# An attention and FFN block on one core: VectorE reads each projection before it takes the maxima of the half step

## The diff under test

In each half step VectorE's read of the projection of the half step ahead of it is moved from behind the maxima, the joining of maxima and the small operations of the output stage to the place in front of the maxima. The other engines' streams are as they were.

```diff
                         if front and (s, place) == (1, 0) and not (isinstance(t, int) and t == -1):
                             front_stats(t + 5)
+                        u = plan.read.get((s, 0) if place else (s - 1, 1))
+                        if u in numbers:
+                            x_reader(*u, numbers[u] % ring(maxima), t + 5, t + 1, c, f)
                         if len(m) > place:
                             reduce_piece(t + 1, m[place])
...
                             dve.wait_ge(c_ohi, c + 1)
                             minus_hi(oT[1][:], oc, oT[0][:]).then_inc(c_olo, 1)
 
-                        u = plan.read.get((s, 0) if place else (s - 1, 1))
-                        if u in numbers:
-                            x_reader(*u, numbers[u] % ring(maxima), t + 5, t + 1, c, f)
                         if front and (s, place) == (1, 1) and not (isinstance(t, int) and t == -1):
                             front_ln(t + 5)
```

## What the kernel has to compute

```python
def attn(x):
    q, k, v = (heads(x @ W.T) for W in (Wq, Wk, Wv))      # 16 heads of 16
    scores = einsum('bhqd,bhkd->bhqk', q, k) / sqrt(16)
    a = softmax(where(causal, scores, -inf))
    return merge(einsum('bhqk,bhkd->bhqd', a, v)) @ Wo.T + bo

def ffn(x):
    hidden = silu(x @ W1.T) * (x @ W3.T)                  # width 1024
    return fwht(hidden) @ W2.T                            # fwht along the width

x = x + layernorm(attn(layernorm(x)))
x = x + layernorm(ffn(layernorm(x)))
```

## Baseline

| | |
|---|---|
| time, median of 3 (lowest to highest) | 1107.11 us (1105.69 to 1111.27) |
| profiled execution: time, span | 1111.88 us, 1110.2 us |
| granted TensorE clock, mean | 0.933 |
| busy: PE, weight load | 927.0 us (83%), 619.3 us (56%) |
| busy: DVE | 676.6 us (61%) |
| busy: ACT | 529.6 us (48%) |
| busy: POOL | 310.0 us (28%) |
| chain that ended last: PE, DVE, ACT, DMA, SP queue | 50%, 14%, 13%, 10%, 6% |

### One profiled run, no edit

The page is one execution under the profiler, slowest core; times in us unless marked ns, Lnnn a source line. Parts: engine busy times, 40 slices in busy tenths (PEclk is TensorE's granted clock), DMA queues, the critical chain, the costliest instruction groups (busy, mean ns, idle before and its releaser), DMA issues.

```text
span 1110.2 us, 18845 instructions
## 1 busy us (share of the span) xinstructions
PE 927.0 (83%) x6928; PEld 619.3 (56%) x6928; DVE 676.6 (61%) x1719; ACT 529.6 (48%) x909; POOL 310.0 (28%) x526
## 2 busy tenths in 40 slices
PE   2779887888888989898989889888989898868786
PEld 2644443433446566665656665555556565558786
DVE  6347667566586666776676666575666673236563
ACT  2212645546464545464546445455545455533433
POOL 0062122031122232323232322233232323224333
PEclk9965989889799999999999999998999999989999
DMA  4535223322232222322313232212030202011110
GB/s 130 201 110 184 97 78 105 106 63 99 78 117 84 77 78 83 99 85 78 106 50 121 62 102 72 65 30 78 25 92 26 87 31 69 20 50 40 40 40 20
DMA packets 79133, 88.21 MB, mean 79 GB/s; under 512 B 12609, under 2 KB 61378, under 8 KB 79042
## 3 DMA queue, kind: packets, MB, share of 16 engines
q1 hardware_dynamic: 79042, 87.02, 24.4%
HBM read 48.45 MB, written 38.01 MB: 78 GB/s over the span
## 4 chain that ended last, share of the span: by engine, by line
PE 50%; DVE 14%; ACT 13%; DMA 10%; SPq 6%; issue 6%; POOL 1%; POOLq 0%; ACTq 0%; DVEq 0%
PE XMp L479 16%; PE Sp L582 9%; ACT Pt L747 9%; PE Vp L599 8%; PE XMp L561 6%; PE XMp L547 6%; DVE m L888 5%; DMA r_scratch<-dr 4%; DMA oT_hi<-r_scratch 3%; PE XMp L571 2%; SPq L349 2%; ACT work L738 2%; DVE work L878 2%; DVE st L816 2%; DVE hw L875 1%
## 5 line engine op out<-in xcount | busy, mean ns | idle before, releaser
L888 DVE TENSOR_REDUCE m<-XMp 128x1 f32<-128x512 f32 (+3 forms) x768 | 388.4, 551 | 271.1 <-PE XMp L571 174.4
L747 ACT ACTIVATE Pt<-Sp 128x1024 f32<-128x1024 f32 (+3 forms) x384 | 309.6, 806 | 173.9 <-PE Sp L582 172.2
L582 PE MATMUL Sp<-Qs,Ks 50*128 50x512 f32 (+3 forms) x768 | 177.9, 459 | 69.9 <-ACT Pt L747 69.1
L582 PEld LDWEIGHTS Sp<-Qs,Ks 50*128 50x128 f32 x768 | 74.9, 191 | 229.2 <-ACT Pt L747 167.6
L561 PE MATMUL XMp<-Ks,Qs 48*128 48x512 f32 (+3 forms) x768 | 170.8, 381 | 28.7 <-DVE m L888 20.3
L599 PE MATMUL Vp<-Pt,Vg 128*32 128x512 f32 (+3 forms) x1536 | 177.0, 522 | 1.2 <-POOL Pt L1007 1.2
L479 PE MATMUL XMp<-nT_hi,w_hi 128*128 128x256 f32 x512 | 113.9, 305 | 27.6 <-DVE work L878 21.3
L1014 POOL TENSOR_TENSOR hh_lo<-work,hh_hi 128x256 fp32r<-128x256 f32 x128 | 93.6, 732 | 142.2 <-ACT hh_hi L687 142.0
L1004 POOL TENSOR_TENSOR spare_p<-spare_p 1x1 f32<-1x1 f32 x128 | 24.3, 190 | 378.6 <-ACT Pt L747 378.6
L561 PEld LDWEIGHTS XMp<-Ks,Qs 48*128 48x128 f32 x768 | 93.7, 202 | 47.7 <-DVE m L888 35.7
L479 PE MATMUL XMp<-nT_lo,w_hi 128*128 128x256 f32 x512 | 105.3, 288 | 0.0
(11 more groups left out here) (100 smaller groups left out, 1252.0 us busy)
## 6 DMA issues: line engine op xcount, KB each, us to landing
Qs<-qk_scratch SPq DMA_DIRECT2D x136, 96.0 KB, 2.3
Ks<-qk_scratch SPq DMA_DIRECT2D x136, 96.0 KB, 2.2
qk_scratch<-qk_hi SPq DMA_DIRECT2D x16, 512.0 KB, 2.8
qk_scratch<-qk_lo SPq DMA_DIRECT2D x32, 256.0 KB, 3.2
qk_scratch<-qk_hi SPq DMA_DIRECT2D x32, 256.0 KB, 3.2
o_scratch<-On SPq DMA_DIRECT2D x32, 256.0 KB, 2.8
work<-in_x SPq DMA_DIRECT2D x21, 256.0 KB, 3.0
work<-o_scratch SPq DMA_DIRECT2D x32, 128.0 KB
```

What stands on the lines that cost most here:

```text
L582: mm = nc.tensor.matmul(Sp[:, half, 0:n], Ks[par][lo:lo + 50, p, kb * P:(kb + 1) * P], Qs[par][lo:lo + 50, p, q0:q0 + n], start=True, stop ...
L747: nc.scalar.activation(Pt[:, s % 2, 2 * p:2 * p + 2, 0:n], Sp[:, :, 0:n], ACT.Exp, scale=SCALE).then_inc(exp_done, 1)
L888: nc.vector.tensor_reduce(dst, Mp[:, n % MB, 0:w], AX.X, ALU.max, negate=True).then_inc(m_red, 1)
```

## On the chip

New time over old: 1.0055, so slower.

With the change the kernel takes 1113.86 us (median of 11, 1109.98 to 1129.58); before it took 1108.95 us (median of 11, 1101.57 to 1111.56). The ratio is 1.0055, with a 95% interval from 1.0029 to 1.0082: slower by about half a per cent, where 1094 us were forecast. Every ratio in this text compares fast runs only, so the slow run of 1129.58 us is not in it, and it can differ a little from the ratio of the medians. The profiled executions lie close together, with spans of 1110.6 us after and 1110.2 us before, but the parts that make them up differ.

A forecast was written before the change was run, and what follows sets the result against it. Where the change acts, the kernel was taken as bound by hand-overs from VectorE to TensorE (reads and maxima). A 14 us gain, 4 us loss and some 3 us given back sum to -13 us: 1094 us, 8 in 10 between 1080 and 1109.

The forecast's parts named there:

- small gains of 3 us: Reading the front's layer norm and q/k sooner in the first bodies, and ffn 6 sooner, gives back some 3 us.
- The mechanism of the gain: Second half of step 3: ffn 4 read and ffn 5 projection run during the division's DMA; 1.3 us saved per body, 14 us.
- The delay in step 1: In step 1 the ffn 1 read precedes the maxima; first maximum 0.86 us later, net loss 0.4 us a body, 4 us.
- The way named to the other side: Maxima 0.86 us later, in step 1 and behind tanh elsewhere, twice in eleven bodies: 1119 us; chance of slower 0.13.

## Review

### Why the prediction was wrong

The forecast was 1094 us, 13 us faster: a gain of 14 us in eleven bodies, in which a read moved ahead of the division lets a projection of TensorE run during the division's DMA, a loss of 4 us by later maxima in step 1, and small gains of 3 us. Measured: 1113.86 us, slower by a ratio of 1.0055 (1.0029 to 1.0082). A read here is VectorE's pair of operations on one FFN projection, which needs ScalarE's tanh of it; ffn 0 to 7 are these projections.

**The step that failed: the sum had no term for the bodies without maxima, and they are the main cause of the outcome.** In these last bodies the read was moved past nothing but small operations of the output stage, and two of those, the division and the rounding rest of its result (what its rounded copy leaves over), are on the chain that the whole rest of the body hangs on. The change made in these bodies alone took 1.0112 of the time before (1.0074 to 1.0150), some 12 us; the whole change with the order of before at just those two places took 0.9931 (0.9899 to 0.9962). So these two places turn a gain into a loss.

By the traces it is the second place: from the division of the first body without maxima to the end, the five executions in which the rest starts 1.4 to 1.7 us after the division in the last four output stages took 163.8 to 166.4 us, and the three in which it starts 2.4 to 2.6 us after it took 173.6 to 174.6. The run with the read ahead of the rounding rest alone is one of these three (174.6 us); that with the read ahead of the division alone took 166.4. The times say it less sharply: 1.0051 (1.0016 to 1.0087) with the read ahead of the rest alone, 1.0015 (0.9980 to 1.0050), which can't be told from nothing, with the read ahead of the division alone. Together this is 1.0066, less than 1.0112 but not beyond the intervals.

**How one read costs this much.** The read of ffn 3 waits for ScalarE's tanh, and on ScalarE that tanh comes behind the copy of the division's result; with all reads ahead in these bodies VectorE stood 0.97 us for it in one of them. The rest needs only the copy; put behind the read it starts 2.45 us after the division in place of 1.40, in each of four bodies. That is 4.2 us of the 10.1 us by which this part of the trace grew with the read ahead of the rest alone. Some 3 us more go with the clock: TensorE waited 2.89 us for the rest in one such body, was then granted 0.50, the level of 1.2 GHz, and the pairs of matmuls of the output projection took 0.63 us in place of 0.40. From the rest to the next reciprocals the body took 15.8 to 16.1 us in all four bodies of this run; before, two of the four took that long, and the other two 14.3 and 14.5. The last 3 us or so are not accounted for, and 1 us of them lies ahead of the first of these bodies' divisions, where the program is that of before. The Trainium skill, in the page "TensorE: Matmul & The Clock Gate", section "What's actually happening", puts it as "the default state is throttled, and activity releases the throttle"; the trace agrees, with 0.50 granted right behind the idle stretch and 1.00 in the stretch of work before it.

**The mechanism of the gain was right, the number of bodies wrong.** In the trace after, what follows the division is the q/k read of 0.68 us and one block of maxima, with ffn 5 already done. But the read of ffn 4 stands at the division only in the six bodies that still have both an FFN and a front (the layer norm and q, k, v projections of a quarter ahead). The forecast set the eleven waits at the division, 31.9 us, beside the eleven bodies with an FFN; in the trace before only 8.7 us of them lie in these six bodies. The bodies up to the tenth alone took 0.990 of the time before (0.986 to 0.994), 11.6 us less by the medians; if all of that is the six bodies', each gained 1.9 us where 1.3 were forecast. From the division of body 4 to that of body 11 the trace of the whole change is 14.0 us shorter.

In the next four bodies, with maxima but no front, the plan has the read of ffn 4 one half step later, behind the division in either order; there it now comes ahead of the maxima for which TensorE waits. These waits are 2.1 to 2.9 us in the four bodies of the trace after, and 1.0 to 1.9 in those of the trace before. Those four bodies alone took 0.9995 of the time before (0.9965 to 1.0024): no gain where over a third of the 14 us was booked.

**The delay in step 1** was sized about right. In body 7 the exponentials of the second half of step 1 start 1.3 us sooner after those of the first half, since ScalarE gets its hidden block sooner, and those of step 2 1.5 us later after them: 0.2 us lost. TensorE's wait for the read of ffn 2 behind it, 1.7 us in each of the six bodies before, was not in the sum and went away as well. But the division waits for a row of DMAs that starts in step 1, and stays 12.3 us behind its first DMA in body 8 before and 12.5 after; so this came back as a longer wait there, 17.6 us in the six bodies in place of 8.7.

**The way named to the other side** was a delay of 0.86 us of the maxima, in step 1 and again where they stand behind reads that wait for ScalarE's tanh, in eleven bodies. In step 1 it was not what happened: bodies with that delay, taken alone, are faster. Its second half shows in the traces of the four bodies without a front, by about 1 us a body; it is not what made the whole slower.

**What stays open.** In the three traces with the read ahead in the four bodies without a front, these take 237.1 to 239.3 us between divisions, and 232.5 to 235.9 us in the other five; the times of these bodies alone (at most 1.0024) do not show a loss of that size. The parts multiply to 0.990 x 0.9995 x 1.0112 = 1.0006, which with its intervals is compatible with 1.0055 but does not show whether they add up exactly.

### What to carry to other kernels

An order that is better in one kind of body may be worse in another built by the same code: before moving an operation, list for each kind what it is moved past, and which of those somebody waits for. On an engine that runs in program order, an operation that waits for another engine should not stand in front of one whose inputs come earlier and which the chain waits for; VectorE's busy share, 61%, says nothing about it. In a stage in which TensorE hangs on one serial chain, a longer wait can cost more than itself: look at the clock that the rows show behind it. An average over bodies is not a price for each: 31.9 us of waits at the division held only 8.7 us where the change could use them.

### What the runs showed of the hardware

In the last body but one that has an output projection, with the read ahead of the division alone, a wait of TensorE of 1.53 us was followed by a projection whose first pairs of matmuls took 0.47 and 0.40 us; in the same body with the read ahead of the rounding rest alone, a wait of 2.89 us was followed by one with 0.76 and 0.63 us, at a granted clock of 0.50. So 1.36 us more of waiting went with about twice that in the length of the body: 27.1 us from division to division, against 24.4 with the shorter wait.

The length of the wait alone does not decide it. In the trace of the whole change TensorE waited 2.11 us for the rounding rest in each of two successive bodies; behind the first wait the granted clock was 1.00 and the body took 14.4 us from the rest to the next reciprocals, behind the second it was 0.56 in the next 2 us and the body took 16.1 us.
